# Graph attention and routed experts: the opening phase shared out anew over four engines

## What was changed

GpSimd makes c2's wide, high and low parts, and the masks of the first two tiles of `adj`, one before c2 and one behind the split of `fc_ext`. VectorE leaves both out. ScalarE loads its Exp table right behind the first square root. TensorE transposes units 6 and 7 before the first block of s2.

```diff
@@ gpsimd
             pool.wait_ge(bias_ready, 1)
+            pool.wait_ge(adj_in[0], 16)
+            pool.tensor_scalar(adj_sb[:, 0, :], adj_sb[:, 0, :], 0.0, MASKED, ALU.is_le, ALU.mult)\
+                .then_inc(mask_ready, 1)
             pool.wait_ge(proj_step, 2 * DB)
+            for b in range(DB):
+                pool.tensor_scalar(c2_wide[:, b, :], ones[:, :], c2_cols[:, b:b + 1], None, ALU.mult)\
+                    .then_inc(c_ready, 1)
+            pool.wait_ge(c_ready, DB)
+            pool.tensor_copy(c2_hi[:, :, :], c2_wide[:, :, :]).then_inc(c2_rounded, 1)
+            pool.wait_ge(c2_rounded, 1)
+            pool.tensor_tensor(c2_lo[:, :, :], c2_wide[:, :, :], c2_hi[:, :, :].bitcast(F32), ALU.subtract)\
+                .then_inc(c2_ready, 1)
             pool.tensor_copy(fc_hi[:, :, :], fc_ext[:, :, :]).then_inc(fc_rounded, 1)
...
             pool.wait_ge(fc_ready, 1)
+            pool.wait_ge(adj_in[1], 16)
+            pool.tensor_scalar(adj_sb[:, 1, :], adj_sb[:, 1, :], 0.0, MASKED, ALU.is_le, ALU.mult)\
+                .then_inc(mask_ready, 1)
             pool.wait_ge(late_in, 16 * LATE)
@@ scalar
             square_root(1, slice(0, T))
+            act.wait_ge(consts, CONSTS)
+            preload(ACT.Exp, 0)
             act.wait_ge(centre_ready, 1)
...
             for c in range(QUADS):
-                if c == 2:
-                    preload(ACT.Exp, 0)
                 act.wait_ge(s2_psum, c + 1)
@@ vector
-            vec.wait_ge(proj_step, 2 * DB)
             vec.wait_ge(consts, CONSTS)
-            for b in range(DB):
-                vec.tensor_scalar(c2_wide[:, b, :], ones[:, :], c2_cols[:, b:b + 1], None, ALU.mult)\
-                    .then_inc(c_ready, 1)
-            vec.wait_ge(c_ready, DB)
-            vec.tensor_copy(c2_hi[:, :, :], c2_wide[:, :, :]).then_inc(c2_rounded, 1)
-            vec.wait_ge(c2_rounded, 1)
-            vec.tensor_tensor(c2_lo[:, :, :], c2_wide[:, :, :], c2_hi[:, :, :].bitcast(F32), ALU.subtract)\
-                .then_inc(c2_ready, 1)
...
-            for t in range(2):
-                mask(t, t, 0)
...
+            masked(1)
             spread_s2(1, 1)
@@ tensor
             keep_busy(WARM_SPLIT, wide_bank[0])
-            pe.wait_ge(c2_ready, 1)
-            spread_rows(0)
             for b in range(DB):
                 turn_rows(0, 6 + b)
-            for c in range(1, QUADS):
+            pe.wait_ge(c2_ready, 1)
+            for c in range(QUADS):
                 spread_rows(c)
```

## The program it belongs to

```python
h = layernorm(x)
s1 = (h @ W[:256]) @ a_w
s2 = (h @ W[256:]) @ a_w
e = s1[:, None] + s2[None, :] + a_b
e = where(e >= 0, e, 0.2 * e)
e = where(adj > 0, e, -9e15)
x = x + softmax(e, axis=1) @ (h @ fc_w + fc_b)
# then: x + top-2 mixture of 8 experts (256 -> 1024 -> 256) of layernorm(x)
```

## Where the time went without the edit

| what | before |
|---|---|
| time, median of 3 runs | 493.74 us (493.23 to 495.0) |
| span of the profiled execution | 494.0 us |
| PE busy, share of the span | 464.6 us (94%) |
| DVE / ACT / POOL busy | 371.9 / 321.4 / 273.9 us |
| warm-up matmuls end, transposes of x start | 15.2 us, 16.33 us |
| four products with `a_w` on VectorE end | 19.03 us |
| first rounded unit on ScalarE starts | 19.05 us |
| last matmul of the warm-up behind the transposes ends | 20.3 us |
| c2's low part done on VectorE | 21.91 us |
| low parts of units 0 to 5 on VectorE | from 21.84 us, 3.67 us in all |
| Exp table load on ScalarE | at 30.59 us, 1.28 us |
| first value matmul | 32.56 us |
| last block of s2 out of PSUM | 33.36 us |
| first row of scores on VectorE (`z`) starts | 33.49 us |
| PE busy from 33.4 to 48.0 us | 14.47 of 14.60 us |
| the two masks on VectorE | from 29.14 us, 2.35 us in all |
| first three loads of `adj`, issue to landing | 4.7, 7.3 and 11.9 us |

### Its profile

How to read it: one execution, slowest core, us unless ns; L and a number is a source line. 1 busy time by engine, 2 the same in 40 slices (tenths; PEclk the granted TensorE clock), 3 DMA queues, 4 the chain that set the end, 5 groups by cost and what they waited for, 6 DMA issues and landing times.

```text
span 494.0 us, 11124 instructions
## 1 busy us (share of the span) xinstructions
PE 464.6 (94%) x3633; PEld 437.5 (89%) x3633; DVE 371.9 (75%) x644; ACT 321.4 (65%) x582; POOL 273.9 (55%) x246
## 2 busy tenths in 40 slices
PE   7699999999999999986999999999999999999991
PEld 7588899989898994976999999999999999999981
DVE  5968799999998773882787787887877777556670
ACT  1557788888888865011776666666666666679980
POOL 2308699999999800177235555555555544456222
PEclk9989999999999999998999999999999999999997
DMA  7406345463639009962112222212222222231100
GB/s 257 164 5 251 129 158 226 148 234 139 243 135 332 1 29 324 349 195 75 33 17 46 43 38 42 41 34 42 42 42 40 42 32 34 33 44 30 16 3 2
DMA packets 28402, 50.53 MB, mean 102 GB/s; under 512 B 3618, under 2 KB 23028, under 8 KB 26324
## 3 DMA queue, kind: packets, MB, share of 16 engines
q1 hardware_dynamic: 20884, 40.83, 23.5%
q0 software_dynamic: 7488, 9.32, 11.3%
HBM read 41.74 MB, written 9.31 MB: 103 GB/s over the span
## 4 chain that ended last, share of the span: by engine, by line
PE 49%; DMA 1%; DVE 1%; issue 1%; POOLq 0%; ACT 0%; POOL 0%; DVEq 0%; ACTq 0%
PE bank L1409 22%; PE bank L1371 18%; PE bank L1388 5%; PE bank L1354 2%; PE bank L1414 2%; DMA out<-y_sb,add_now 1%; DMA x_rows<-xn_dram,gather_now 1%; POOLq L65 0%; DVE h_lo L1127 0%; DVE w_lo L1102 0%; DVE w_lo L1082 0%; DVE h_hi L1125 0%; ACT w_hi L521 0%; POOL x_rows L470 0%; ACT y_sb L731 0%
## 5 line engine op out<-in xcount | busy, mean ns | idle before, releaser
L486 POOL DMA_INDIRECT out<-y_sb,add_now x39 | 71.2, 1827 | 108.9 <-ACT y_sb L731 89.4
L433 POOL TENSOR_TENSOR z<-z,relu_part 128x1024 f32<-128x1024 f32 x32 | 106.5, 3348 | 2.8 <-ACT relu_part L547 2.5
L721 ACT ACTIVATE h_full<-bank,b_cols 128x256 f32<-128x256 f32 (+1 forms) x184 | 69.5, 444 | 50.4 <-DVE h_lo L1127 48.2
L521 ACT ACTIVATE w_hi<-w_sb 128x1024 fp32r x76 | 78.1, 1058 | 15.4 <-PE bank L1371 13.7
L1409 PE MATMUL bank<-w_hi,h_hi 128*128 128x256 f32 x304 | 86.6, 285 | 0.9 <-DVE w_lo L1102 0.9
L1409 PE MATMUL bank<-w_lo,h_hi 128*128 128x256 f32 x304 | 86.0, 283 | 0.0
L1409 PE MATMUL bank<-w_hi,h_lo 128*128 128x256 f32 x304 | 85.9, 283 | 0.0
L1255 PE MATMUL bank<-v_hi,pt_hi 128*128 128x256 f32 x256 | 77.9, 304 | 4.5 <-DVE pt_lo L876 2.7
L1371 PE MATMUL bank<-xt_hi,w_hi 128*128 128x256 f32 x256 | 74.6, 291 | 0.0
L1371 PE MATMUL bank<-xt_hi,w_lo 128*128 128x256 f32 x256 | 73.1, 286 | 0.0
L1371 PE MATMUL bank<-xt_lo,w_hi 128*128 128x256 f32 x256 | 73.1, 285 | 0.0
(11 more groups left out here) (197 smaller groups left out, 1072.1 us busy)
## 6 DMA issues: line engine op xcount, KB each, us to landing
adj_sb<-adj SPq DMA_DIRECT2D x16, 1024.0 KB, 4.8
w_sb<-L_ffn_W SPq DMA_DIRECT2D x16, 512.0 KB, 5.6
w_sb<-L_ffn_W SPq DMA_DIRECT2D x8, 1024.0 KB, 11.9
x_sb<-x SPq DMA_DIRECT2D x4, 512.0 KB, 5.3
out<-x_sb SPq DMA_DIRECT2D x4, 512.0 KB, 6.5
xn_dram<-xn SPq DMA_DIRECT2D x4, 512.0 KB, 5.3
x_rows<-xn_dram,gather_now POOLq DMA_INDIRECT x39, 2.9
out<-y_sb,add_now POOLq DMA_INDIRECT x39, 3.9
```

The costliest lines, as they stand in the source:

```text
L433: pool.tensor_tensor(z[:, par, cols], z[:, par, cols], relu_part[:, cols], ALU.add)\
L486: pool.indirect_dma_start(out=out, out_offset=bass.IndirectOffsetOnAxis(ap=add_now[:, par, h:h + 1], axis=0), in_=y_sb[:, par, h, :], in_o ...
L521: return act.activation(dst, src, ACT.Copy)
L721: act.activation(h_full[:, b % 2, i * n:(i + 1) * n], h_bank[k][:, i * n:(i + 1) * n], ACT.Relu, bias=b1_cols[:, bass.ds(e * FB + m * b + ...
```

## Timing with the edit

Run time went up by 0.75%.

| what | before | after |
|---|---|---|
| time, median of 6 runs each | 494.37 us (493.18 to 495.64) | 498.05 us (496.73 to 499.57) |
| ratio after to before | | 1.0075 (95% interval 1.0055 to 1.0096) |
| first block of s2 on TensorE | 23.26 us | 28.34 us |
| first value matmul | 32.56 us | 34.02 us |
| first row of scores on VectorE | 33.49 us | 34.95 us |

The kernel became slower by 0.75%. The profiled execution after is the fastest of its six (496.73 us, span 494.9 us) and the one before has a span of 494.0 us, so their spans differ by 0.9 us where the medians differ by 3.68; the traces are used for the opening, the medians for the whole. In the traces the first value matmul comes 1.46 us later; what else makes up the 3.68 us, these two traces do not show.

A forecast was written before the change was run, and what follows sets the result against it. TensorE, waiting for x's low parts before s2 and nearly always busy from 33 us, was taken to bound the kernel; about 1 us earlier start, 1.9 transposes and about 0.6 clock made 3.5 us, thus 490.2 us, range 487.8 to 493.2.

The forecast's parts named there:

- the size of the mask's delay: First mask on GpSimd beside VectorE's normalisation: 2.6 us at the cast's rate, one microsecond of delay allowed, s2 at 22.3 us.
- The way to end slower that was named: Mask takes 5 us or more on GpSimd, holds normalisation as long; s2 near 26 us at low clock, 497 us; slower 0.10.
- the earlier start of s2: s2 products on TensorE start at 22.3 us instead of 23.26 us, worth about 1 us.
- the transposes: Eight transposes behind the first block of s2 on TensorE fill the wait ahead of it instead, worth 1.9 us.
- the clock: TensorE's granted clock, 0.50 when s2 starts, should fall later or not at all, worth about 0.6 us.
- the same reckoning: GpSimd makes c2 from about 19.1 us in about 2 us, ready at 21.1 us if free; mask delay added, s2 22.3 us.
- The second mask lies off the path: Second mask on GpSimd, like the two VectorE masks, was claimed to lie off the path; no size given.

## Looking back

### Why the prediction was wrong

The prediction was 490.2 us, with 0.10 for slower; the kernel took 498.05 us.

**Main cause.** The first mask, one instruction of 2048 columns on GpSimd, took 7.12 us from 15.70 us on, and for that time VectorE could not go on with the normalisation: 9.53 us instead of 2.66, with one instruction of 7.27 us among seven of 0.4. The transposes of units 2 to 7, c2, the low parts and s2 all stand behind it; GpSimd's own list did not hold c2 up, as GpSimd stood idle for 2.92 us after the mask until VectorE had made c2's columns. With both masks on VectorE and all else of the change kept the kernel took 490.86 us, ratio 0.9922 (0.9893 to 0.9952); with the first mask alone put on GpSimd in the old kernel it took 502.33 us, 1.0163 (1.0135 to 1.0191). With the first mask on GpSimd and the second on VectorE the changed kernel took 497.38 us, so the second mask is no cause of weight there. Of the 7.2 us between the medians of the change and of the version with both masks on VectorE, 5.97 stand in the opening (first value at 34.02 against 28.05 us); the spans of the two traced executions differ by 5.2, and the rest I have not taken apart.

The Trainium skill, page "SBUF — State Buffer", section "SBUF: two separate sides", says that VectorE and GpSimd share a pair of SBUF ports as an exclusive lock: between a GpSimd operation and a VectorE operation in a 2-port performance mode (or one with two SBUF inputs, where GpSimd's reads SBUF), whoever starts first keeps the pair for the whole instruction. The normalisation agrees in its times: its one long instruction, 7.27 us, starts with the 7.12 us mask at 15.70 us and ends 0.15 us after it. That VectorE's instruction was in such a mode no run here shows; the runs show the hold, and that the mask causes it.

**The step that failed: the size of the mask's delay.** The forecast said that the mask and VectorE's normalisation would not run freely side by side, and that was right; the term for it, one microsecond, was too small. I took the mask at the rate of GpSimd's cast, 1.28 ns an element, for 2.6 us, and allowed one microsecond of delay. The mask took 3.48 ns an element, 7.12 us, and the normalisation took 6.87 us longer; s2 started 5.95 us later than with both masks on VectorE (28.34 against 22.39 us). No row of before had a tensor_scalar on GpSimd, so the cast was a neighbour of another kind; even the subtraction's rate there, 2.46 ns, would have given 5.0 us. The second half of the slip is the allowance itself: VectorE's cast of 256 had taken 1.39 us beside a 1.27 us subtraction on GpSimd, starting 0.04 us after it and ending 0.16 us after it: a row that fits a hold for the whole instruction and gave no reason for a part of it.

**The way to end slower that was named** was this one, with a mask of 5 us or more that holds the normalisation as long, and 497 us. Its mechanism came true, and its chance was too low. That its time was so near is partly luck: s2 started at 28.34 us and not near 26, but its products then ran at full clock (1.00; 5.68 us in all) and not at the low one that the 497 us assumed.

**The gains came, with errors that offset each other.** The forecast put 1 us on the earlier start of s2, 1.9 us on the transposes and 0.6 us on the clock, 3.5 us in all. With both masks on VectorE the kernel gained 3.07 us by the medians, and 4.51 us in the opening of its trace.

- s2 started 0.87 us earlier than before. That is no hit for the 1 us, which had the microsecond of mask delay in it: without a mask on GpSimd the same reckoning gives s2 near 21.3 us and a gain of 2 us. GpSimd had c2 ready at 22.05 us, as it needed 2.5 us for it and not 2 (each of its two fills took 0.60 us). But TensorE was busy without a gap from 16.69 us until it started s2 at 22.39 us, at a clock of 0.57 up to 20 us, so the work ahead of s2 in TensorE's own list, and not c2, set that start.
- The transposes took 1.56 us between two s2 products of the kernel before (25.96 to 27.52 us); their row's 1.91 us runs on into the next product.
- The 24 products themselves took 5.66 us instead of 7.74, so the clock gave 2.08 us, where I had 0.6: it was 1.00 through the whole stretch, against 0.68 before.

No cost of c2 on GpSimd or of the early Exp load shows in this trace; neither was run alone.

**"The second mask lies off the path"** held in the change: with and without it the ratio is the same within the intervals. It does not hold wherever that mask stands. With the first mask back on VectorE, where the second one can hold it, the second one alone made the kernel 1.0139 (1.0101 to 1.0176) of before: VectorE's mask lasted 7.43 us, TensorE then stood 2.99 us, and its clock was half from 38.0 to 52.5 us.

### What to carry to other kernels

Moving work to an idle GpSimd is not free of VectorE: look at what VectorE runs in the time of the new instruction, and count it as held for the whole length of that instruction, unless a row shows otherwise. Such rows exist here: in the change VectorE's reduction took its usual 0.41 us from 0.09 us behind the start of GpSimd's second mask on, and its eight subtractions out of PSUM took 4.87 us beside GpSimd's c2 work, 0.61 us each as before. Price an operation on another engine only by a row of the same operation there; where there is none, take the dearest neighbour and put the chance of the loss accordingly. Read a busy row several times its usual length as a wait.

### What the runs showed that I had not expected

- **A mask on GpSimd takes nearly six times as long as on VectorE**: 7.10 to 7.24 us in every trace that has one, against 1.22. It took as long while VectorE was held (7.12 us) as while VectorE worked through the first row of scores beside its last 2.4 us (7.10 us). The Trainium skill, page "GPSIMD Engine Reference", section "3.1 Elementwise — side-by-side cycle accounting", states about 1.8 cycles an element at best and about 2.6 for two inputs; with its 1.2 GHz that is an estimate of 3.1 to 4.4 us. The traces show 7.1 us here, and they decide.
- **The hold is not the same for every instruction.** In the change VectorE's `earlier`, with two inputs from SBUF, took 4.13 us where it takes 0.29 beside no mask, but it ended 2.44 us before GpSimd's second mask did at 37.36 us. The scores behind it, also with two inputs from SBUF, took their usual 2.29 us beside that mask. The skill's "whole instruction" does not fit these two rows; why, no run here shows.
- **A wait of 2.99 us on TensorE was followed by 14.5 us at half clock** in the changed kernel with the first mask back on VectorE, although TensorE was busy all through them (14.50 of 14.50 us): the value tiles and transposes at that clock cost 7.1 us, about twice the 3.4 us that the wait cost.
